# Experts of 64: from 61 passes of two 64-row slots to 45 passes of four 32-row slots

### Which function is being tuned?

```python
def _L2_ffn_ref(x, router_w, bias_corr, Wg, Wu, Wd, sWg, sWu, sWd):
    E, G, TG, K = (64, 8, 4, 6)
    H, HS = (160, 512)
    ...
    shared = jax.nn.silu(xf @ sWg) * (xf @ sWu) @ sWd
    scores = jax.nn.sigmoid(xf @ router_w.T)
    biased = scores + bias_corr
    # the 4 best of 8 groups of experts, then the 6 best experts in them
    ...
    w = w / (w.sum(axis=-1, keepdims=True) + 1e-20)
    combine = jnp.zeros((S, E), dtype=x.dtype).at[rows, topk_idx].add(w)
    g = jnp.einsum('sc,ech->seh', xf, Wg)
    u = jnp.einsum('sc,ech->seh', xf, Wu)
    h = jax.nn.silu(g) * u
    routed = jnp.einsum('seh,ehc->sc', combine[:, :, None] * h, Wd)
    return shared + routed
```

### What does the change do?

Slots have 32 rows, and a pass has four of them in four column tiles of 32; there are 180 slots in 45 passes. Twelve homes of weights, three for each quarter, lie in parts of several buffers that are free at that time. The loads of a pass wait for the down product of three passes before. The remainder goes in groups of three passes, its weights keep homes of their own, and a load of them is skipped where the expert stays. The step table is read for each pass. The weights of the next layer are loaded after pass 8 and not at the start of the stage. The results are copied out one pass earlier. The diff, cut to its core:

```diff
...
-    place_hot = [lf[0:R, 1408 + 64 * i:1472 + 64 * i] for i in range(RING)]
-    slot_value = [lf[0:R, 1792 + 128 * i:1792 + 128 * i + NH] for i in range(RING)]
+    place_hot = [lf[0:R, 1472 + 32 * i:1504 + 32 * i] for i in range(RING)]
+    slot_value = [lf[0:R, 1664 + 192 * i:1664 + 192 * i + NH] for i in range(RING)]
...
-                nc.gpsimd.iota(order_int[:, at:at + NU - 1], pattern=[[1, NU // r.CHAINS], [NU // r.CHAINS, r.CHAINS]],
-                               base=at, channel_multiplier=0).then_inc(s["order"], 1)
-                nc.gpsimd.iota(order_int[:, at + NU - 1:at + NU], pattern=[[1, 1]], base=at + NU - 1, channel_multiplier=0)\
-                    .then_inc(s["order"], 1)
+            nc.gpsimd.iota(order_int, pattern=[[NU, 4], [1, NU // r.WR], [NU // r.WR, r.WR]], base=0, channel_multiplier=0)\
+                .then_inc(s["order"], 1)
...
             unit(7)
             for j in range(T * K):
                 pe.wait_ge(s["place_hot"], 2 * (j + 1))
-                for h in range(2):
-                    last = nc.tensor.matmul(b.ps[64 * h:64 * h + 64, 7, 0:NU], place_hot[j % RING],
+                for h in range(4):
+                    last = nc.tensor.matmul(b.ps[32 * h:32 * h + 32, 7, 0:NU], place_hot[j % RING],
                                             slot_value[j % RING][:, NU * h:NU * (h + 1)], start=(j == 0),
-                                            stop=(j == T * K - 1), tile_position=(0, 64 * h))
+                                            stop=(j == T * K - 1), tile_position=(0, 32 * h))
                 last.then_inc(s["table_mm"], 1)
             for t in range(T):
                 down(t)
...
-    WR, RR, GR, GU, early = 8, 2, 8, KD * 320, 2
-    CHAINS = WR // 2
+    WR, GR, GU, early = 3, 8, KD * 320, 2
...
     def __init__(self, nc, b, A, *args):
         super().__init__(nc, b, A, *args)
-        at = [1792 * ((u + 4) % self.WR) for u in range(self.WR)]
-        self.w_all = [b.W[:, x:x + 1792] for x in at]
-        self.w_gu = [b.W[:, x:x + self.GU] for x in at]
-        self.w_down = [b.W[:, x + self.GU:x + 1792] for x in at]
-        self.w_rest = [b.W[:, 14336 + 1024 * g:15360 + 1024 * g] for g in range(self.RR)]
-        self.steps = [b.LOGC[:, :, :].rearrange("p t n -> p (t n)")[:, at:at + 2 * self.ns].bitcast(I32)
-                      for at in (256, 896, 1024)]
+        xn, hf, vf = (x[:, :, :].rearrange("p t n -> p (t n)") for x in (b.XN, b.H, b.V))
+        xt, ht = (x[:, :, :].rearrange("p k n -> p (k n)") for x in (b.XT, b.HT))
+        pf, lf = (x[:, :, :].rearrange("p t n -> p (t n)") for x in (b.P, b.LOGC))
+        homes = [(b.W, 7168), (b.W, 8960), (b.W, 10752), (b.W, 12544),
+                 (xn, 0), (b.W, 14336), (b.W, 0), (b.W, 1792),
+                 (xt, 0), (ht, 2880), (b.W, 3584), (b.W, 5376)]
+        self.w_all = [x[:, at:at + 1792] for x, at in homes]
+        self.w_gu = [x[:, at:at + self.GU] for x, at in homes]
+        self.w_down = [x[:, at + self.GU:at + 1792] for x, at in homes]
+        self.w_rest = [x[:, at:at + 512] for x, at in ((pf, 2048), (pf, 2560), (hf, 2048), (vf, 2048))]
+        self.steps = lf[:, 640:640 + 8 * self.ns].bitcast(I32)
         self.in_rows = [*b.gathered, *(b.V[:, t, :] for t in range(4))]
-        self.gates = b.LOGC[:, :, :].rearrange("p t n -> p (t n)")[0:R, 576:576 + T * self.k]
-
-    def read_steps(self, sp, at, n):
-
-        kept = []
-        for i, table in enumerate(self.steps):
-            regs = [self.step_registers[i][j] for j in range(n)]
-            sp.load(regs, table[0:1, at:at + n])
-            kept.append([sp.snap(x, min_val=0, max_val=self.ne - 1 if i == 0 else 1) for x in regs])
-        return kept
-
-    def load_weights(self, sp, u, h, e, new, used):
-        home, q = (2 * u + h) % self.WR, 32 * (u % 4)
-        sp.dma_start(self.w_all[home], self.weights("L2_ffn_Wgud", e), cond=new).then_inc(self.w_in[home], 16)
-        sp.dma_start(self.w_rest[u // 4 % self.RR][q:q + 32, 512 * h:512 * (h + 1)], self.weights("L2_ffn_Wd_rest", e),
-                     cond=used).then_inc(self.rest_in[u // 4 % self.RR], 16)
+        self.gates = lf[0:R, 576:576 + T * self.k]
+
+    def read_step(self, sp, u):
+
+        regs = self.step_registers[u % self.WR]
+        sp.load(regs, self.steps[0:1, 8 * u:8 * u + 8])
+        return [sp.snap(x, min_val=0, max_val=self.ne - 1 if i < 4 else 1) for i, x in enumerate(regs)]
+
+    def load_main(self, sp, u, j, step):
+        home = 4 * (u % self.WR) + j
+        sp.dma_start(self.w_all[home], self.weights("L2_ffn_Wgud", step[j]), cond=step[4 + j])\
+            .then_inc(self.w_in[u % self.WR], 16)
+
+    def load_rest(self, sp, u, j, step):
+        q = 32 * (u % 3)
+        sp.dma_start(self.w_rest[j][q:q + 32, :], self.weights("L2_ffn_Wd_rest", step[j]), cond=step[4 + j])\
+            .then_inc(self.rest_in[u // 3 % 2], 16)
 
 
...
         @block.sync
         def _(sp):
-            sp.dma_start(W1[:, :], A["L3_gnn_W12"][:, 0:2048]).then_inc(p.g3_weights, 16)
-            sp.dma_start(W2[:, :], A["L3_gnn_W12"][:, 2048:4096]).then_inc(p.g3_weights, 16)
-            sp.dma_start(b.RB[:, 0:1024], A["L3_gnn_b12"].partition_broadcast(128)).then_inc(p.g3_rows, 16)
-            sp.dma_start(b.router[:, 0:KD * 8], A["L3_ffn_gate_w"]).then_inc(p.f3_in, 16)
-            sp.dma_start(b.RB[:, 1856:1864], A["L3_ffn_gate_b"].partition_broadcast(128)).then_inc(p.f3_in, 16)
+            steps = [r.read_step(sp, u) for u in range(WR)]
+            for j in range(4):
+                r.load_main(sp, r.early, j, steps[r.early])
+            for u in range(r.early):
+                for j in range(4):
+                    r.load_rest(sp, u, j, steps[u])
             clear_retired(sp, retired)
-            for u in range(r.early, NU):
-                j = 2 * (u - r.early) % 8
-                if j == 0:
-                    experts, news, useds = r.read_steps(sp, 2 * u, min(8, 2 * (NU - u)))
-                if 2 * u >= WR:
-                    sp.wait_ge(s["d_mm"], u - WR // 2 + 1)
-                if u >= 4 * RR:
-                    sp.wait_ge(s["y_mm"], 4 * (u // 4 - RR + 1))
-                for h in range(2):
-                    r.load_weights(sp, u, h, experts[j + h], news[j + h], useds[j + h])
+            for u in range(WR, NU + 1):
+                if u < NU:
+                    sp.wait_ge(s["d_mm"], u - WR + 1)
+                    step = r.read_step(sp, u)
+                    for j in range(4):
+                        r.load_main(sp, u, j, step)
+                if u - 1 >= 3:
+                    sp.wait_ge(s["y_mm"], 3 * ((u - 1) // 3))
+                for j in range(4):
+                    r.load_rest(sp, u - 1, j, steps[-1])
+                if u < NU:
+                    steps.append(step)
+                if u == 8:
+                    sp.dma_start(W1[:, :], A["L3_gnn_W12"][:, 0:2048]).then_inc(p.g3_weights, 16)
+                    sp.dma_start(W2[:, :], A["L3_gnn_W12"][:, 2048:4096]).then_inc(p.g3_weights, 16)
+                    sp.dma_start(b.RB[:, 0:1024], A["L3_gnn_b12"].partition_broadcast(128)).then_inc(p.g3_rows, 16)
+                    sp.dma_start(b.router[:, 0:KD * 8], A["L3_ffn_gate_w"]).then_inc(p.f3_in, 16)
+                    sp.dma_start(b.RB[:, 1856:1864], A["L3_ffn_gate_b"].partition_broadcast(128)).then_inc(p.f3_in, 16)
 
         @block.gpsimd
...
 
             def gate_up(u):
                 pe.wait_ge(s["xt_ready"], u + 1)
-                for h in range(2):
-                    pe.wait_ge(w_in[(2 * u + h) % WR], 16 * ((2 * u + h) // WR + 1))
+                pe.wait_ge(w_in[u % WR], 64 * (u // WR + 1))
                 if u >= 2:
                     pe.wait_ge(s["h_ready"], 2 * (u - 1))
                 for k in range(KD):
-                    for h in range(2):
-                        last = nc.tensor.matmul(b.ps[HALF[h], 1 + u % 2, 0:2 * HE], xT[u % 2][:, k, HALF[h]],
-                                                Wgu[(2 * u + h) % WR][:, k, :], start=(k == 0), stop=(k == KD - 1),
-                                                tile_position=(0, 64 * h))
+                    for j in range(4):
+                        last = nc.tensor.matmul(b.ps[QUARTER[j], 1 + u % 2, 0:2 * HE], xT[u % 2][:, k, QUARTER[j]],
+                                                Wgu[4 * (u % WR) + j][:, k, :], start=(k == 0), stop=(k == KD - 1),
+                                                tile_position=(0, 32 * j))
                 last.then_inc(s["gu_mm"], 1)
 
             def rest_transposed(g):
-                pe.wait_ge(s["h_ready"], 2 * (4 * g + members(g)))
+                pe.wait_ge(s["h_ready"], 2 * (3 * g + 3))
                 if g:
                     pe.wait_ge(s["rest_ready"], g)
-                nc.tensor.transpose(b.ps[:, 3, 256:384], rest[g % 2], b.ident[:, :]).then_inc(s["rest_mm"], 1)
```

(131 more changed lines are left out.)

### What does the profiler show before the change?

How to read it: one execution, slowest core, us unless ns; L and a number is a source line. 1 busy time by engine, 2 the same in 40 slices (tenths; PEclk the granted TensorE clock), 3 DMA queues, 4 the chain that set the end, 5 groups by cost and what they waited for, 6 DMA issues and landing times. The chain is left out here.

```text
span 2491.2 us, 33816 instructions
## 1 busy us (share of the span) xinstructions
PE 2335.4 (94%) x11401; PEld 1509.1 (61%) x11401; DVE 1126.0 (45%) x2712; ACT 717.6 (29%) x1398; POOL 649.4 (26%) x652
## 2 busy tenths in 40 slices
PE   5898969999999999999999999999989998889998
PEld 4475547757757765466576576576644444457775
DVE  8733985545545546735344344253623333530002
ACT  0422333323343322225134144153212221112211
POOL 0563666506506510000101101001124542101110
PEclk9898989999999998999999999999989998979999
DMA  3122026517507523020110110010056553558885
GB/s 90 49 72 72 1 84 213 147 31 232 150 28 228 152 69 112 17 81 1 58 60 22 37 60 23 34 51 13 18 174 230 176 187 116 123 201 306 319 292 194
DMA packets 73533, 281.58 MB, mean 113 GB/s; under 512 B 22298, under 2 KB 22426, under 8 KB 65438
## 3 DMA queue, kind: packets, MB, share of 16 engines
q1 hardware_dynamic: 38363, 188.09, 22.1%
q0 software_dynamic: 35008, 91.33, 12.4%
HBM read 354.71 MB, written 30.43 MB: 155 GB/s over the span
## 5 line engine op out<-in xcount | busy, mean ns | idle before, releaser
L86 PE MATMUL ps<-XT,W 128*128 128x250 f32 (+1 forms) x1200 | 334.6, 434 | 3.5 <-ACT XT L1420 1.6
L86 PEld LDWEIGHTS ps<-XT,W 128*128 128x128 f32 x1200 | 228.5, 193 | 106.1 <-issue 21.7
L1150 PE MATMUL ps<-XN,W 128*128 128x512 f32 x498 | 256.7, 598 | 2.6 <-ACT GT L1472 2.6
L1856 POOL TENSOR_TENSOR H<-H,RB 125x512 f32<-125x512 f32 x40 | 50.6, 1267 | 724.0 <-DVE XN L2179 611.6
L2706 PE MATMUL ps<-W,HT 128*64 128x320 f32 x976 | 146.2, 442 | 4.7 <-issue 4.7
L2563 POOL DMA_INDIRECT result_rows<-KT,LOGC x77 | 78.3, 1017 | 260.5 <-DVE KT L3292 212.7
L86 PE MATMUL ps<-W,HT 128*128 128x512 f32 (+1 forms) x312 | 139.9, 602 | 0.8 <-ACT HT L3261 0.5
L86 PEld LDWEIGHTS ps<-HT,W 128*128 128x128 f32 x1088 | 126.5, 195 | 8.8 <-issue 7.7
L86 PE MATMUL ps<-HT,W 128*128 128x128 f32 x1088 | 126.7, 278 | 0.8 <-DVE HT L3272 0.8
L1126 POOL DMA_INDIRECT XT<-node_rows,LOGC x81 | 77.1, 952 | 173.8 <-DMA node_rows<-V 122.3
L1288 PEld LDWEIGHTS ps<-P,QT 128*128 128x128 f32 x672 | 89.2, 194 | 44.4 <-issue 44.4
(11 more groups left out here) (618 smaller groups left out, 4175.4 us busy)
## 6 DMA issues: line engine op xcount, KB each, us to landing
W<-in_L_ffn_Wgud SPq DMA_DIRECT2D x122, 896.0 KB
W<-in_L_ffn_w SPq DMA_DIRECT2D x36, 2048.0 KB, 7.8
W<-in_L_gnn_Wqkv SPq DMA_DIRECT2D x4, 3072.0 KB, 9.9
W<-in_L_gnn_W SPq DMA_DIRECT2D x5, 2048.0 KB, 14.9
W<-in_L_gnn_Wm SPq DMA_DIRECT2D x4, 2048.0 KB, 7.7
W<-in_L_ffn_Wd_rest SPq DMA_DIRECT2D x122, 64.0 KB
W<-result_rows SPq DMA_DIRECT2D x5, 1344.0 KB
RB<-in_L_gnn_rows SPq DMA_DIRECT2D x24, 256.0 KB, 4.2
```

The costliest lines, as they stand in the source:

```text
L86: last = nc.tensor.matmul(out, lhs(k), rhs(k), start=(k == 0), stop=(k == nk - 1))
L1150: nc.tensor.matmul(b.ps[:, n % PR, :], b.EAT[:, t * 128:(t + 1) * 128], We[layer], start=True, stop=True)\
L1856: ins = nc.gpsimd.tensor_tensor(b.H[0:R, t, :], b.H[0:R, t, :], b.RB[0:R, at:at + D], ALU.add)
```

### What were the times without the change?

| what | value |
|---|---|
| median of 3 runs | 2492.73 us (2490.6 to 2494.98) |
| profiled execution: its own time, its span | 2492.98 us, 2491.2 us |
| TensorE busy over the span | 2335.4 us (94%) |
| mean granted TensorE clock | 0.964 |
| gate and up matmuls of the 64 experts, first and last start | 1836.1 and 2091.0 us |
| TensorE busy and granted clock, 1900 to 1950 us | 50.00 of 50 us, 1.00 |
| DMA share and rate, 1900 to 1950 us | 0.69, 231 GB/s |
| VectorE, ScalarE, GpSimd busy, 1900 to 1950 us | 16.08, 10.81, 24.88 us |

### What was predicted before the run?

The routed stage was taken as bound by TensorE: 67 us saved by fewer passes, less 9 for packing, 20 for stalls, 4 for first passes and 2 for tables, gives 32 us, so 2460 us, between 2430 and 2490.

### What happened to the run time?

The edit cost 0.84% of the run time.

| what | before | after |
|---|---|---|
| median | 2493.15 us (4 runs) | 2514.75 us (2508.66 to 2517.13, 4 runs) |
| ratio | | 1.0084, 95% interval 1.0071 to 1.0097 |
| span of the profiled execution | 2491.2 us | 2511.7 us |
| gate and up products of the 64 experts, first and last start | 1836.1 and 2091.0 us | 1837.7 and 2115.2 us |
| mean granted TensorE clock | 0.964 | 0.952 |

The stage has 16 passes fewer and takes 277.5 us where it took 254.9 us. It grew by 22.6 us, which accounts for all of the 20.5 us by which the span grew.

What follows compares the result with a forecast made beforehand.

Steps and rivals of the forecast that it cites:

- A pass of four 32-column tiles: Routed stage: four tiles run side by side, a pass keeps 4.18 us, 45 passes take 188 us and 67 us go.
- The packing loss: Routed stage: a little loss in packing of 0.2 us a pass gives 9 us back.
- Some 35 loads and a few more: Routed stage: its 33.8 MB are some 35 loads; twelve runs instead of eight make a few more, in fewer passes.
- One new load in a pass: Weight loads of the routed stage: one nearly fits, two stall by about 3 us; some 20 us for stalls.
- The lead of 4.6 us: Down product's end to gate product after the next: 4.6 us for register read, up to eight issues and the load.
- The first passes, which all load afresh: First three passes of the routed stage, which all load their weights afresh: 4 us lost.
- The tables: Slot tables grow from 122 to 180 columns: 1 to 2 us lost.
- The strongest way to slower: Routed stage: TensorE runs only two of four column tiles at once, 45 passes take 341 us, 2579 us; slower had chance 0.11.

### Why was the prediction wrong?

The main cause: the changed kernel issues a weight load too late. In the routed stage of the 64 experts, 22 of the passes after the third load new weights. In 15 of these TensorE stood still, 58 us together: the last load was issued 1.1 to 3.4 us before TensorE wanted it (4.3 and 6.6 us in two passes), and the product began 4.9 to 10.2 us after the issue. The granted clock fell to 0.50 in such stalls, and a gate product behind one took 4.49 us in place of 2.36. Together the passes are late by 84 us, which is more than the 67 us that 16 passes fewer save. With the loads after the first three passes left out, the kernel took 2434.44 us, 59 us less than before the change.

The forecast was 2460 us, 32 us faster; measured were 2514.75 us, a ratio of 1.0084 (1.0071 to 1.0097). Step by step:

- A pass of four 32-column tiles was to keep its length, so that 16 passes or 67 us go. This held. The gate product takes 2.36 us for 32 instructions, against 2.37 us for 16 before, and a pass 4.23 us on average where no load is new, against 4.18 us.
- The packing loss of 0.2 us a pass, 9 us in all, is not there.
- Some 35 loads and a few more were expected, from the 33.8 MB of the stage. These bytes also held remainder weights and those of the next layer. The changed kernel makes 34 main loads, 25 of them after the first three passes; so the loads were fewer than thought, and each cost more.
- One new load in a pass was to fit nearly, two to stall by about 3 us, some 20 us in all: this is the step that failed. The mechanism was named, but its size was 84 us, four times as much. A single new load did not fit: in 11 of the 19 later passes that have just one, TensorE stood still for 2.7 to 6.8 us, and in one for 1.1 us. The sum took 2.3 us for the transfer and put no number on the landing. In the pass whose product starts at 1955.13 us a single load was issued at 1949.42 us, and the product began 5.7 us later; the hardware queue moved only the 0.92 MB of that load meanwhile, and the rate of all queues together rose to 434 GB/s only from 1952 us on. The Trainium skill, "DMA: Bandwidth & Descriptors", section "Anatomy of one DMA — SWDGE (gpsimd) path", gives about 2.0 us fixed and the bytes at 436 GB/s for a DMA from GpSimd; for 0.92 MB that is an estimate of 4.1 us. This trace shows 5.7 us for a load from SyncE with gathers beside it, and the measurement decides.
- The lead of 4.6 us was taken from TensorE's timeline, and the register read and the issues were named as part of it, without a number. In the changed kernel SyncE's first issue for a pass starts 1.0 us after the end of the down product at the earliest, since it first reads eight registers (0.28 us where the read stands ahead of the wait), and each issue that is skipped takes another 0.36 us. With the remainder load moved back by one pass, reading the registers ahead of the wait as well took the kernel from 2493.76 to 2471.66 us, 22 us less.
- The wait for the remainder product was missed altogether. The remainder weights now have one home (buffer) for each place in a group of three passes, so their load waits for the product of the group before, and the main loads of the next pass stand behind it on the same queue. SyncE stood there 14 times, 60.3 us. With that load issued one pass later the kernel took 2493.76 us, 21 us less, and the third passes of a group were late by 5.7 us in place of 32.
- The weights of the next layer, which the change issues behind the loads of pass 8, had no term. In the pass after it the load was issued at 1890.70 us behind their 2.1 MB, and the product began 10.2 us later, with the DMA engines full (384 GB/s from 1888 to 1900 us). That pass waited 6.8 us, the longest wait of the stage. No run moved these weights alone, so what they cost is not shown.
- The clock was left out. In the pass whose product starts at 1955.13 us, TensorE was idle from 1950.80 us on, the granted clock was 0.53 from 1953 to 1954 us and 0.50 in the microsecond after, which is the level of 1.2 GHz, and the gate product that followed took 4.49 us in place of 2.36. The passes after the third are late by 84 us and the third by 7 us; TensorE's waits for weights are 65 us of these 91 us, and most of the rest is the low clock.
- The first passes, which all load afresh, were put at 4 us; the third pass of the stage is late by 7 us. The tables were put at 1 to 2 us; the stage starts 1.6 us later (1836.1 and 1837.7 us).
- The strongest way to slower was seen in two tiles out of four running at once. It did not happen. The time ended slower by a way that the sum held as a small term.

Home and queue act in series. Four homes for each quarter, with the remainder wait left in front, changed nothing: 2516.24 us. Four homes and the wait moved gave 2478.45 us, with the wait on main weights down from 69.3 to 13.1 us. The other way round, the old kernel with three passes of lead for four lost 18 us (2512.19 us). Both kernels with four homes loaded the remainder weights for every slot; how far four homes would go without the 21.3 us that TensorE waited for these in the faster one stays open. With three homes the best run, 2471.66 us, still has 46 us of late passes.

### What carries over to other kernels?

Where a change makes the passes between two loads fewer or a ring shorter, write the lead of a load as a sum from the event that frees its buffer: wait, register reads, issues ahead of it, issue to landing; and hold it against a duration from issue to landing, not against bytes over rate. Look at everything else that waits on the same queue: a small load with its own condition holds back the large ones behind it, and then more buffers for the large ones bring nothing (2516.24 us with four homes, 2514.75 us with three). A stall that dropped TensorE's clock to 0.50 cost up to 2.1 us more in the next gate product (4.49 us for 2.36).

### What did the runs show of the hardware?

- Column tiles of 32 with 128 rows of 32-bit weights run four at a time without loss against two of 64: 32 instructions of 320 columns in 2.36 us, where 16 in two tiles of 64 took 2.37 us.
- An issue of SyncE that is skipped by its condition still takes a place on the queue: its record is 0.07 us long, but the next one starts 0.36 us later (1949.07 and 1949.42). A real one takes 0.34 to 0.36 us, and 0.65 us to the next (1949.42 to 1950.07).
- Of the 5.7 us from the issue of one load of 0.92 MB to the product that waited for it, the first 2.6 us passed before the rate of all queues rose (164 GB/s and 145 GB/s in the two microseconds before 1952 us, 434 GB/s in the next).
